# Narrow heads' projections: the next tile's rows are split earlier, and the wait for the memsets moves to the first turn

## The chip, the cores and the metric

One Trainium2 chip, one of its cores. The metric is the device time of one execution in microseconds (us); of the kernel before, three runs are shown. The profile is of one more execution of the same program.

## What is computed

The reference is two layers on 1024 tokens of 256 numbers, all in float32, each sub-layer with a layer norm in front and a residual add behind: a latent attention with 16 wide heads, a mixture of 8 experts with a shared one, a one-head attention, the experts again, then a causal attention of 16 narrow heads (16 numbers each), a gated feed-forward with a Walsh-Hadamard transform, a gated cumulative sum, and that feed-forward again. The part around the change is the narrow attention:

```python
qkv = x @ w_qkv                                   # x: layer norm of the stream, [1024, 256] @ [256, 768]
q, k, v = (qkv[:, :, 0], qkv[:, :, 1], qkv[:, :, 2])
q = q / scale
scores = jnp.einsum('bqhd,bkhd->bhqk', q, k)
scores = jnp.where(causal_mask[None, None], scores, NEG)
attn = jax.nn.softmax(scores, axis=-1)
out = jnp.einsum('bhqk,bkhd->bqhd', attn, v).reshape(b, s, HIDDEN)
return out @ w_out
```

## The kernel before

The kernel runs one stage after the other; each stage is a block in which the five engines have programs of their own, joined by semaphores, and a block ends for all engines together. The change is in `heads_projections` (L1635 to L1809). It makes queries, keys and values of the narrow heads for eight tiles of 128 tokens. It is followed by `head_pairs`, which makes the scores and the softmax, and comes after the second mixture of experts.

A product of two float32 matrices is made in three passes (`split3`, L62): each operand is held as a high part, rounded by a ScalarE copy, and a low part, the difference that VectorE makes. For one tile t the stage does this:

- VectorE normalizes the tile (`ln.vector_scale`, L215). TensorE transposes it into the bank `ps_x` (`rows` of TensorE, L221). ScalarE's `rows` copies the high part (L1736), VectorE's `rows` makes the low part (L1765). There are two buffers for these parts, and one `ps_x`.
- TensorE's `project(t)` makes the values, six matmuls of 256 columns into `ps_v`, and then queries and keys, six matmuls of 512 columns into `ps_qk` (two buffers). It waits for both parts of the tile.
- ScalarE copies the values' high part (L1747), VectorE makes their low part (L1784).
- ScalarE copies the high parts of queries and keys into the staging area `st` (L1752, two instructions), and VectorE makes the low parts there (L1790, two). `st` has one buffer.
- TensorE's `turn(t)` (L1711) transposes `st` with sixteen 128x128 transposes into the four banks of `ps_t`. It waits for the low parts of t and for `keep` of the tile before.
- `keep(t)`: ScalarE copies two of the banks to `qq` (L1741), VectorE the other two to `qk` (L1771).

The order of all of it is written out by hand in the loops over t. TensorE goes project(t), rows(t+1), turn(t-1). ScalarE goes values(t), high parts(t), rows(t+1), keep(t-1). VectorE goes values(t), keep(t-1), low parts(t), rows(t+1), normalize(t+2). Each engine works off its list in that order.

GpSimd fills constants in this stage: three memsets in `st`, three in `vx`, the values' array, and two of 64x2048 in `q_s`, where the next stage keeps its queries (L1800 to L1809). Each counts up the semaphore `filled`, to 8. TensorE waits for all eight ahead of project(0) (L1717). SyncE only starts the load of one small matrix here. The copies of queries into `q_s` by DMA are in the next block (L1877).

In the profile the arrays show by the memory that they share: `f_w_l` holds the weights' and the rows' parts, `f_w2f_l` is `st`, `f_w_h` is `q_s`, `ch_vx` is `vx`.

Of the kernel before, what the change touches and what calls it, by code (L numbers as in the profile page):

```python
# [14 lines left out]
NT = T // P  # L15
# [46 lines left out]
def split3(pe, out, lhs, rhs, start, stop):  # L62


    (lh, ll), (rh, rl) = lhs, rhs
    pe.matmul(out, lh, rh, start=start, stop=False)  # L66
    pe.matmul(out, lh, rl, start=False, stop=False)  # L67
    return pe.matmul(out, ll, rh, start=False, stop=stop)  # L68
# [1566 lines left out]
def heads_projections(nc, g, dram):  # L1635
# [3 lines left out]
    with ExitStack() as ctx:  # L1639
# [25 lines left out]
        filled = b.sem("filled")  # L1665
# [13 lines left out]
        @block.sync  # L1679
        def _(sp):  # L1680

            sp.dma_start(g.had[:], dram["had"]).then_inc(g.ffn_loaded, 16)

        @block.tensor
        def _(pe):
            def rows(t):
                if t >= 1:
                    pe.wait_ge(xt_lo, t)
                ln.tensor_transpose(pe, ps_x, t)

            def project(t):
                pe.wait_ge(xt_hi, t + 1)
                pe.wait_ge(xt_lo, t + 1)
                if t >= 2:
                    pe.wait_ge(st_lo, 2 * t - 2)
                if t >= 1:
                    pe.wait_ge(v_lo, t)
                for out, cols, sem in ((ps_v[:, 0:D], slice(2 * D, 3 * D), v_done), (ps_qk[:, t % 2], slice(0, 2 * D), qk_done)):
                    for c in range(KD):
                        cs = slice(c * P, (c + 1) * P)  # L1700
                        mm = split3(pe, out, (xt_h[:, t % 2, cs], xt_l[:, t % 2, cs]), (w_h[:, c, cols], w_l[:, c, cols]),
                                    c == 0, c == KD - 1)
                    mm.then_inc(sem, 1)

            def turn(t):
                pe.wait_ge(st_lo, 2 * t + 2)
                if t >= 1:
                    pe.wait_ge(by_scalar, 2 * t)
                    pe.wait_ge(by_vector, 2 * t)
                for c in range(2 * NP):  # L1710
                    mm = pe.transpose(ps_t[:, c // 4, (c % 4) * P:(c % 4 + 1) * P], st_flat[:, c * P:(c + 1) * P],  # L1711
                                      g.ident[:])
                mm.then_inc(st_t_done, 1)

            rows(0)
            pe.wait_ge(w_lo, 2)
            pe.wait_ge(filled, 8)  # L1717
            for t in range(NT):
                project(t)
                if t + 1 < NT:  # L1720
                    rows(t + 1)
                if t >= 1:
                    turn(t - 1)
            turn(NT - 1)

        @block.scalar
        def _(act):
            act.wait_ge(g.loaded_wqkv, 16)
            for cols, scale in parts:
                act.activation(w_h[:, :, cols], w[:, :, cols], ACT.Copy, scale=scale).then_inc(w_hi, 1)  # L1730

            def rows(t):
                act.wait_ge(ln.xn_read, t + 1)
                if t >= 2:
                    act.wait_ge(qk_done, t - 1)
                act.activation(xt_h[:, t % 2], ps_x[:, 0:KD * P], ACT.Copy).then_inc(xt_hi, 1)  # L1736

            def keep(t):
                act.wait_ge(st_t_done, t + 1)
                for n in range(2):  # L1740
                    act.activation(g.qq[:, 4 * n:4 * n + 4, t * P:(t + 1) * P],  # L1741
                                   ps_t[:, n, :].rearrange("p (k c) -> p k c", c=P), ACT.Copy).then_inc(by_scalar, 1)

            rows(0)
            for t in range(NT):
                act.wait_ge(v_done, t + 1)
                act.activation(g.vx[:, :, t, :, 0:HD], values, ACT.Copy).then_inc(v_hi, 1)  # L1747
                act.wait_ge(qk_done, t + 1)
                if t >= 1:
                    act.wait_ge(st_t_done, t)  # L1750
                for a in range(2):
                    act.activation(HIGH[a], twice[t % 2][a], ACT.Copy).then_inc(st_hi, 1)  # L1752
                if t + 1 < NT:
                    rows(t + 1)
                if t >= 1:
                    keep(t - 1)
            keep(NT - 1)

        @block.vector
        def _(v):  # L1760
            def rows(t):
                v.wait_ge(xt_hi, t + 1)
                if t >= 2:
                    v.wait_ge(qk_done, t - 1)
                v.tensor_tensor(xt_l[:, t % 2], ps_x[:, 0:KD * P], xt_h[:, t % 2].bitcast(F32),  # L1765
                                ALU.subtract).then_inc(xt_lo, 1)

            def keep(t):
                v.wait_ge(st_t_done, t + 1)
                for n in range(2, 4):  # L1770
                    v.tensor_copy(g.qk[:, 4 * n - NP:4 * n + 4 - NP, t * P:(t + 1) * P],  # L1771
                                  ps_t[:, n, :].rearrange("p (k c) -> p k c", c=P)).then_inc(by_vector, 1)

            ln.vector_scale(v, 0)
            ln.vector_last(v)
            ln.vector_scale(v, 1)
            rows(0)
            for n, (cols, scale) in enumerate(parts):
                v.wait_ge(w_hi, n + 1)
                v.scalar_tensor_tensor(w_l[:, :, cols], w[:, :, cols], scale, w_h[:, :, cols].bitcast(F32),  # L1780
                                       ALU.mult, ALU.subtract).then_inc(w_lo, 1)
            for t in range(NT):
                v.wait_ge(v_hi, t + 1)
                v.tensor_tensor(g.vx[:, :, t, :, 2 * HD:3 * HD], values, g.vx[:, :, t, :, 0:HD].bitcast(F32),  # L1784
                                ALU.subtract).then_inc(v_lo, 1)
                if t >= 1:
                    keep(t - 1)
                v.wait_ge(st_hi, 2 * t + 2)
                for a in range(2):
                    v.tensor_tensor(LOW[a], qk[:, t % 2, a], ONE_HIGH[a].bitcast(F32), ALU.subtract).then_inc(st_lo, 1)  # L1790
                if t + 1 < NT:
                    rows(t + 1)
                if t + 2 < NT:
                    ln.vector_scale(v, t + 2)
            keep(NT - 1)
# [1149 lines left out]
```

## Time and profile before

| what | value |
|---|---|
| median of three runs | 1332.3 us (1328.56 to 1333.15) |
| the profiled execution's own time | 1325.59 us |
| its span in the profile | 1323.8 us |
| busy: TensorE, VectorE, ScalarE, GpSimd | 89%, 59%, 53%, 26% of the span |
| mean granted TensorE clock | 0.959 of full |
| the stage of the change, first to last work | 811.3 to 877.7 us |

Times within the profile are counted from the start of the span. A line of the timeline gives the start, the time from that start to the end of the last merged instruction, the engine, the source line, what is written and read, the count, and in brackets how long the engine had been idle before it and what released it.

### The profile page before, as it was taken

The page shows a single profiled execution, that of the slowest core. Times are in us where ns is not written, and L with a number is a line of the kernel's source. Part 1 is how long each engine was busy: PE and PEld are TensorE (multiplying, and loading weights), DVE is VectorE, ACT ScalarE, POOL GpSimd, SP SyncE. Part 2 cuts the span into 40 slices and gives each one's busy share as a digit, 9 for nine tenths or more (in the row PEclk, how much of TensorE's full clock was granted, in tenths as well). Part 3 has the DMA queues.
Part 4 walks back from the last instruction along what each step waited for, and adds up shares of the span by engine and source line. Part 5 has one row for each costly group of instructions (what it writes and reads, how often), then busy time and mean ns, then how long its engine had stood idle before and what let it go on. Part 6 is the DMA issues. An engine that isn't in the chain of part 4 may idle for free. (4 is left out here: it accounts for less than half of the span.)

```text
span 1323.8 us, 22336 instructions
## 1 busy us (share of the span) xinstructions
PE 1174.2 (89%) x7132; PEld 971.5 (73%) x7132; DVE 787.6 (59%) x1875; ACT 702.5 (53%) x1520; POOL 347.6 (26%) x345
## 2 busy tenths in 40 slices
PE   6978999999998899998989996679999995998798
PEld 3535877777777789997879995557777764886587
DVE  3755877777877455654446654457877845336621
ACT  3536767777776254543335553338888884323122
POOL 2632322123300400000000002006676660432023
PEclk9987999999999989999989997989999998998799
DMA  4200000000000500000000000010010200000000
GB/s 155 72 22 4 20 20 4 21 19 16 20 7 12 164 32 0 0 1 1 0 24 1 0 0 3 0 48 17 17 33 17 80 1 26 1 1 11 1 1 32
DMA packets 13101, 29.93 MB, mean 23 GB/s; under 512 B 2480, under 2 KB 8096, under 8 KB 12384
## 3 DMA queue, kind: packets, MB, share of 16 engines
q1 hardware_dynamic: 11792, 27.96, 7.0%
q10 hardware_dynamic: 1232, 0.98, 0.3%
q8 instruction: 44, 0.72, 0.2%
q14 instruction: 33, 0.27, 0.1%
HBM read 23.36 MB, written 1.11 MB: 18 GB/s over the span
## 5 line engine op out<-in xcount | busy, mean ns | idle before, releaser
L911 DVE TENSOR_REDUCE a_negmax<-a_ps_s 128x1 f32<-128x128 f32 (+7 forms) x128 | 95.9, 749 | 52.3 <-PE a_ps_s L765 51.0
L856 ACT ACTIVATE a_pt_h<-a_ps_t 128x512 fp32r<-128x512 f32 (+1 forms) x192 | 86.4, 486 | 56.5 <-PE a_ps_t L774 56.4
L936 DVE TENSOR_TENSOR a_pt_l<-a_ps_t,a_pt_h 128x512 fp32r<-128x512 f32 (+1 forms) x192 | 100.6, 551 | 19.8 <-ACT a_pt_h L856 17.1
L2143 POOL TENSOR_TENSOR f_w2f_l<-g_space,f_w_l 128x512 fp32r<-128x512 f32 x72 | 92.1, 1291 | 62.1 <-ACT g_space L2019 61.6
L2012 ACT ACTIVATE f_w_l<-c_ps_t 128x512 fp32r<-128x512 f32 x144 | 86.1, 598 | 39.7 <-PE c_ps_t L1944 33.0
L844 ACT ACTIVATE g_space<-a_ps_s,a_negmax 128x128 f32<-128x128 f32 (+7 forms) x128 | 95.2, 744 | 16.9 <-DVE a_negmax L911 14.5
L66 PE MATMUL m_ps_b<-m_w_h,m_xt_h 128*128 128x352 f32 (+1 forms) x288 | 99.8, 346 | 2.1 <-DVE m_xt_l L1274 2.1
L774 PE MATMUL a_ps_t<-g_ident,g_space 128*128 128x128 f32 x576 | 85.4, 275 | 15.9 <-DVE a_pt_l L936 15.9
L67 PE MATMUL m_ps_b<-m_w_l,m_xt_h 128*128 128x352 f32 (+1 forms) x288 | 94.9, 329 | 0.0
L68 PE MATMUL m_ps_b<-m_w_h,m_xt_l 128*128 128x352 f32 (+1 forms) x288 | 94.8, 329 | 0.0
L1252 ACT ACTIVATE m_silu<-m_ps_b 128x176 f32<-128x176 f32 x144 | 44.0, 317 | 91.9 <-PE m_ps_b L68 91.4
L1896 PE MATMUL c_ps_s<-c_qk,f_w_h 128*128 128x512 f32 (+1 forms) x192 | 78.3, 413 | 8.4 <-DVE c_part L2054 4.4
L1959 PE MATMUL c_ps_u<-f_w_l,ch_vx 128*128 128x512 f32 (+3 forms) x248 | 81.2, 375 | 2.2 <-POOL f_w2f_l L2143 1.6
L2054 DVE TENSOR_REDUCE c_part<-c_ps_s 128x1 f32<-128x512 f32 (+3 forms) x128 | 72.7, 588 | 15.5 <-PE c_ps_s L1896 8.0
L792 PE MATMUL a_ps_u<-a_pt_h,a_v 128*128 128x256 f32 x320 | 80.8, 287 | 0.6 <-issue 0.4
L66 PE MATMUL a_ps_s<-h_kt_h,a_q_h 128*128 128x512 f32 (+1 forms) x192 | 75.7, 394 | 3.9 <-DVE a_v L973 3.7
L774 PEld LDWEIGHTS a_ps_t<-g_ident,g_space 128*128 128x128 f32 x576 | 61.9, 141 | 18.2 <-issue 9.8
L792 PE MATMUL a_ps_u<-a_pt_l,a_v 128*128 128x256 f32 x320 | 75.1, 281 | 0.0
L1286 DVE SCALAR_TENSOR_TENSOR m_hid<-m_ps_b,m_comb,m_silu 128x176 f32<-128x176 f32 x128 | 49.5, 398 | 41.0 <-ACT m_silu L1252 38.7
L989 POOL TENSOR_TENSOR g_space<-g_neg_half 1x1 f32<-1x1 f32 x63 | 10.8, 185 | 236.6 <-PE a_ps_s L765 149.0
L1942 PE MATMUL c_ps_t<-f_w_h,c_qk 128*128 128x512 f32 (+1 forms) x192 | 71.5, 402 | 0.0
L68 PE MATMUL a_ps_s<-h_kt_h,a_q_l 128*128 128x512 f32 (+1 forms) x192 | 66.9, 349 | 0.0
(377 smaller groups left out, 3533.8 us busy)
## 6 DMA issues: line engine op xcount, KB each, us to landing
a_wh<-wh SPq DMA_DIRECT2D x8, 576.0 KB, 3.7
g_space<-a_rows SPq DMA_DIRECT2D x16, 256.0 KB, 3.8
f_w_h<-c_qq SPq DMA_DIRECT2D x14, 256.0 KB, 3.6
g_space<-w SPq DMA_DIRECT2D x8, 397.0 KB, 4.9
c_qq<-w SPq DMA_DIRECT2D x1, 2048.0 KB, 8.5
mr_w_raw<-w SPq DMA_DIRECT2D x1, 1536.0 KB, 9.2
g_X<-x SPq DMA_DIRECT2D x1, 1024.0 KB, 5.5
g_space<-wb SPq DMA_DIRECT2D x1, 1024.0 KB, 4.7
```

Of the source, the lines that this page charges most:

```text
L66: pe.matmul(out, lh, rh, start=start, stop=False)
L67: pe.matmul(out, lh, rl, start=False, stop=False)
L68: return pe.matmul(out, ll, rh, start=False, stop=stop)
L774: mm = pe.transpose(ps_t[:, lt.slot(s, job), (k - k0) * P:(k - k0 + 1) * P], p[:, i % lt.SLOTS_P, k * P:(k + 1) * P], g.ident[:])
L792: mm = pe.matmul(ps_u[:, u % 2, cols], v3[:, k, head:head + 2, :], part[:, lt.row(u) + k, cols], start=(k == 0 and part is pt_h), stop=(k ...
L844: act.activation(p[:, i % lt.SLOTS_P, 0:(q + 1) * P], ps_s[:, i % 2].rearrange("p a c -> p (a c)")[:, 0:(q + 1) * P], ACT.Exp, bias=negmax ...
L856: act.activation(pt_h[:, lt.row(u) + k0:lt.row(u) + k1, i % 2 * P:(i % 2 + 1) * P], ps_t[:, lt.slot(s, job), 0:(k1 - k0) * P].rearrange("p ...
L911: v.tensor_reduce(negmax[:, i % lt.SLOTS_P:i % lt.SLOTS_P + 1], ps_s[:, i % 2].rearrange("p a c -> p (a c)")[:, 0:(q + 1) * P], AX, ALU.ma ...
L936: v.tensor_tensor(pt_l[at], ps_t[:, lt.slot(s, job), 0:(k1 - k0) * P].rearrange("p (k c) -> p k c", c=P), pt_h[at].bitcast(F32), ALU.subtr ...
L1959: mm = pe.matmul(ps_u[:, u % 2, 512 - size:512], g.vx[:, n, k].rearrange("p h c -> p (h c)"), half[r % nj.SLOTS_P][:, col:col + size], sta ...
L2012: act.activation(p_h[t % nj.SLOTS_P], bank, ACT.Exp).then_inc(high_done, 1)
L2143: pool.tensor_tensor(p_l[t % nj.SLOTS_P], p_f[:, nj.low_index[t] % nj.SLOTS_F, :], p_h[t % nj.SLOTS_P].bitcast(F32), ALU.subtract).then_in ...
```

## The change

In TensorE's list the wait for all eight memsets goes from ahead of project(0) to iteration t = 1, behind project(1) and rows(2) and ahead of turn(0). In ScalarE's list rows(t+1) goes from behind the high parts of t to a place ahead of them, right behind the values. In VectorE's list rows(t+1) goes from behind the low parts of t to a place right behind the values and ahead of keep(t-1). The normalization of t+2 stays where it is. The number of instructions on ScalarE, VectorE and TensorE is the same.

```diff
@@ TensorE
             rows(0)
             pe.wait_ge(w_lo, 2)
-            pe.wait_ge(filled, 8)
             for t in range(NT):
                 project(t)
                 if t + 1 < NT:
                     rows(t + 1)
+                if t == 1:
+                    pe.wait_ge(filled, 8)
                 if t >= 1:
                     turn(t - 1)
@@ ScalarE
                 act.activation(g.vx[:, :, t, :, 0:HD], values, ACT.Copy).then_inc(v_hi, 1)
+                if t + 1 < NT:
+                    rows(t + 1)
                 act.wait_ge(qk_done, t + 1)
                 if t >= 1:
                     act.wait_ge(st_t_done, t)
                 for a in range(2):
                     act.activation(HIGH[a], twice[t % 2][a], ACT.Copy).then_inc(st_hi, 1)
-                if t + 1 < NT:
-                    rows(t + 1)
                 if t >= 1:
                     keep(t - 1)
@@ VectorE
                                 ALU.subtract).then_inc(v_lo, 1)
+                if t + 1 < NT:
+                    rows(t + 1)
                 if t >= 1:
                     keep(t - 1)
                 v.wait_ge(st_hi, 2 * t + 2)
                 for a in range(2):
                     v.tensor_tensor(LOW[a], qk[:, t % 2, a], ONE_HIGH[a].bitcast(F32), ALU.subtract).then_inc(st_lo, 1)
-                if t + 1 < NT:
-                    rows(t + 1)
                 if t + 2 < NT:
                     ln.vector_scale(v, t + 2)
```

## Rows read from the trace of the kernel before

**Rows 1.** Waits, 810 to 882 us: who waited, us in total, times, longest.

```profile
DVE c_qk L1771 <- PE c_ps_t L1711: 19.6, 8, 2.5
...
PE c_ps_v L66 <- ACT f_w_l L1736: 16.4, 7, 2.4
...
PE c_ps_v L66 <- POOL f_w_h L1809: 8.9, 1, 8.9
```

**Rows 2.** Timeline of TensorE, first tiles, one middle tile, the end.

```profile
821.20 0.55 PE L66 MATMUL c_ps_v<-f_w_l 128*128 128x256 f32 x1 [8.93 <-POOL f_w_h L1809]
...
825.18 0.63 PE L221 MATMUL c_ps_x<-g_ident,c_ln_xn 128*128 128x128 f32 x2
827.72 0.36 PE L66 MATMUL c_ps_v<-f_w_l 128*128 128x256 f32 x1 [1.91 <-ACT f_w_l L1736]
...
829.90 0.38 PE L221 MATMUL c_ps_x<-g_ident,c_ln_xn 128*128 128x128 f32 x2
830.12 1.91 PE L1711 MATMUL c_ps_t<-g_ident,f_w2f_l 128*128 128x128 f32 x16
...
836.85 1.91 PE L1711 MATMUL c_ps_t<-g_ident,f_w2f_l 128*128 128x128 f32 x16
841.18 0.36 PE L66 MATMUL c_ps_v<-f_w_l 128*128 128x256 f32 x1 [2.42 <-ACT f_w_l L1736]
...
870.27 1.91 PE L1711 MATMUL c_ps_t<-g_ident,f_w2f_l 128*128 128x128 f32 x16
874.43 1.94 PE L1711 MATMUL c_ps_t<-g_ident,f_w2f_l 128*128 128x128 f32 x16 [2.26 <-ACT c_qq L1741]
```

**Rows 3.** Timeline of VectorE, the beginning and one middle tile.

```profile
813.22 0.42 DVE L1765 TENSOR_TENSOR f_w_l<-c_ps_x,f_w_l 128x256 fp32r<-128x256 f32 x1 [0.38 <-ACT f_w_l L1736]
813.56 1.82 DVE L1780 SCALAR_TENSOR_TENSOR f_w_l<-g_space,f_w_l 128x512 fp32r<-128x512 f32 x2
...
838.79 1.29 DVE L1771 CAST c_qk<-c_ps_t 128x512 fp32r<-128x512 f32 x2 [2.51 <-PE c_ps_t L1711]
840.00 0.75 DVE L1790 TENSOR_TENSOR f_w2f_l<-c_ps_qk,f_w2f_l 128x256 fp32r<-128x256 f32 x2
840.66 0.41 DVE L1765 TENSOR_TENSOR f_w_l<-c_ps_x,f_w_l 128x256 fp32r<-128x256 f32 x1
840.99 0.41 DVE L215 TENSOR_SCALAR c_ln_xn<-g_X,g_mean_var,g_rstd 128x256 f32<-128x256 f32 x1
```

**Rows 4.** Timeline of ScalarE, the first tile and one middle tile.

```profile
825.42 1.08 ACT L1752 ACTIVATE f_w2f_l<-c_ps_qk 128x512 fp32r<-128x512 f32 x2 [2.17 <-PE c_ps_qk L68]
...
838.86 1.09 ACT L1752 ACTIVATE f_w2f_l<-c_ps_qk 128x512 fp32r<-128x512 f32 x2 [3.03 <-PE c_ps_t L1711]
839.83 0.39 ACT L1736 ACTIVATE f_w_l<-c_ps_x 128x256 fp32r<-128x256 f32 x1
840.09 1.11 ACT L1741 ACTIVATE c_qq<-c_ps_t 128x512 fp32r<-128x512 f32 x2
842.16 0.38 ACT L1747 ACTIVATE ch_vx<-c_ps_v 128x256 fp32r<-128x256 f32 x1 [0.97 <-PE c_ps_v L68]
```

**Rows 5.** Timeline of GpSimd: the large memsets of the stage.

```profile
813.89 1.74 POOL L1805 MEMSET ch_vx<- 128x1920 f32 x1
815.59 1.80 POOL L1806 MEMSET ch_vx<- 128x2048 f32 x1
817.44 3.65 POOL L1809 MEMSET f_w_h<- 64x2048 f32 x2
```

**Rows 6.** Busy time by stretch: length, PE, PEld, DVE, ACT, POOL, granted clock, DMA.

```profile
812.00:813.00 1.00, 0.27 (x2) 0.03 (x1) 0.76 (x5) 1.00 (x2) 0.41 (x1) 0.76 0.22 66
...
826.00:827.00 1.00, 0.00 (x0) 0.00 (x0) 0.47 (x2) 0.78 (x3) 0.00 (x0) 0.91 0.00 0
...
880.00:881.00 1.00, 0.84 (x4) 0.45 (x4) 0.77 (x3) 0.36 (x1) 0.00 (x0) 0.89 0.87 213
...
896.00:906.00 10.00, 9.71 (x53) 7.10 (x52) 7.58 (x15) 8.23 (x16) 6.97 (x6) 0.91 0.00 1
```

## The prediction

> **What bounds the kernel now.** TensorE is the busiest engine of the page, so the first question is where it stands still in this stage. The view of waits has three rows that matter [rows 1]. TensorE waited 8.9 us once, for the last memset. It waited seven times, 16.4 us in total, for the parts of the next tile's rows; ScalarE is named there, though VectorE comes later. VectorE waited 19.6 us for the turns. So in the middle tiles the two wait on each other in a ring, while neither is full.
>
> The timelines give the ring. Call the end of a turn T; for the turn that starts at 836.85, T = 836.85 + 1.91 = 838.76 [rows 2]. VectorE starts `keep` at 838.79, then makes the low parts (840.00), the rows' low part (840.66 to 841.07), and the normalization (840.99 to 841.40) [rows 3]. TensorE starts the next project at 841.18, 0.11 after the rows' low part [rows 2]. It then needs 829.90 - 827.72 = 2.18 for project and 830.12 - 829.90 = 0.22 for the rows, and turns for 1.91. Sum from T: 2.42 + 2.18 + 0.22 + 1.91 = 6.73, and the turns do start 836.85 - 830.12 = 6.73 apart. Five such periods lead from the first turn to the sixth; turn(6) starts at 870.27, 6.52 after turn(5), as tile 8 does not exist.
>
> **Part 1: the wait for the memsets.** Now project(0) starts at 821.20, 0.11 after the last memset ends (817.44 + 3.65 = 821.09) [rows 2, 5]. Without that wait it needs the weights' low parts, which end at 813.56 + 1.82 = 815.38 [rows 3], so it starts at 815.48: 5.72 earlier. It runs at half clock in both: the granted clock fell in the slice from 812 to 813 (0.76), before either start [rows 6], and in the row of 821.20 to 825.18 project(0) takes 3.98 against 2.18 later [rows 2]. The new wait stands ahead of turn(0). The memsets end at 821.09 as before, and turn(0) comes at 823.5 (below), so 2.4 us of slack hide it; behind it in TensorE's list stands everything else, so had the memsets lasted longer than that, each us would be paid. The 5.6 us of memsets left at 815.5 would have to take 43% longer. They run now beside ScalarE and VectorE work of tile 0. The row with neighbours says little changes: the memset of 1920 columns, beside L1780, took 1.74 (0.91 ns a column), the ones of 2048 with nobody beside 1.8 each (0.88) [rows 5]. I take 0, with ends of 0 and 0.1 (four long ones by 0.03), all inside the slack.
>
> Would memsets slow VectorE in turn? Its rows' low part beside memsets took 0.42, alone 0.41 [rows 3]; I take nothing, with an end of one memset, 1.8. The Trainium skill (SBUF — State Buffer, Who interferes with whom) says that GpSimd and VectorE share one port pair that is locked for a whole instruction, which by the long memset would be that 1.8; but it exempts VectorE instructions with one input in SBUF, as those of tile 0 here are, and the row agrees.
>
> **Part 2: the start of the pipeline.** With the new lists: project(0) 815.48 to 819.46 at half clock, rows(1) on TensorE 0.63 to 820.09 [rows 2]. ScalarE's rows(1) takes 0.39, VectorE's 0.41, with some 0.06 to 0.11 per handover: 821.04. TensorE starts project(1) at 821.14. The high parts of tile 0 now come behind rows(1) on ScalarE, from 820.5 to 821.6, and the low parts from 821.6 to 822.35, normalize(2) to 822.7 [rows 3, 4]. If the clock is full again by 821.1, project(1) ends at 823.32, rows(2) at 823.54, turn(0) runs 823.54 to 825.45. Before it ended at 830.12 + 1.91 = 832.03. Gain up to here 6.6 (5.7 of it part 1). On the clock: before, it rose in the slice of 826, 4.9 us after project(0) began, with TensorE at work nearly without a break [rows 2, 6]. 4.9 us after 815.48 is 820.4. The new gap between rows(1) and project(1), 1.05, could put that off; ends: project(1) and turn(0) wholly at half clock, 1.80 + 0.2 + 1.7 = 3.7 lost, or nothing. I take nothing, being nearest to the row.
>
> **Part 3: the steady state.** In the new lists rows(t+1) is split during the turn, long before T, so project(t+1) follows the turn without a gap. In the trace the last matmul's end overlaps the next start: two transposes last 0.38 in their row, and what follows starts 0.22 after them [rows 2]; so project(t+1) starts at T - 0.16. It wants rows(t+2) at T - 0.16 + 2.18 = T + 2.02. There a wait stays that the diff does not move: rows(t+2) needs normalize(t+2), and this stands last in VectorE's list. From T: keep and both low parts as before end at 840.75 - 838.76 = 1.99; the normalization takes the place of the rows' low part, and ends at 841.07 - 838.76 = T + 2.31; with 0.10 of handover TensorE starts rows(t+2) at T + 2.41, stands 0.4 still, and turn(t), queued behind it, starts at T + 2.63 and ends at T + 4.54. The other conditions of that turn are earlier: low parts T + 2.0, ScalarE's keep at T + 2.17 (two high parts 1.09, two keeps 1.11, less overlap), as the last turn shows, which starts 874.43 - 872.18 = 2.25 after T and names ScalarE's keep [rows 2, 4]. What follows on ScalarE, values (0.38) and rows (0.39), and on VectorE, values and rows (0.4 each), ends by T + 3.8, before the next project asks at T + 4.4. So no list is full: the period is 4.54 in place of 6.73, 2.19 saved. That holds for five periods: 10.95. The sixth, to the end of turn(6), has no rows and no normalization; ScalarE's keep bounds it, 2.25 + 1.91 = 4.16, where it was 6.52: 2.36 saved. From turn(6) to the end nothing changes (high parts, keep, turn(7), keep).
>
> Does TensorE really stand behind the waiting rows? The Trainium skill (TensorE: Matmul & The Clock Gate, The mechanism) says matmuls start in program order while weight loads may be pulled ahead. By the first half of that the period is 4.54; if turn(t) could slip ahead of the rows as well, it would be the 4.16 of rival 1. The sum takes the order of the program, which every row of the timelines keeps.
>
> **Sum.** 6.6 + 10.95 + 2.36 = 19.9 us. The stage ends for all engines together, and the next starts with copies of this one's results; its DMAs are issued in its own block. All of the 19.9 therefore moves the end. Own time of the profiled execution: 1325.59 - 19.9 = 1305.7 us. It lay 6.7 below the median of the runs shown; the same gain from the median gives 1332.3 - 19.9 = 1312.4 us.
>
> **Unknown around it.** The next stage begins at half clock: it fell within 880 to 881 and was back within 896 to 906 [rows 6], about 17 us. Moved 20 us earlier, this and later dips may come out some us longer or shorter, in which TensorE does half the work: 2 us to either side.
>
> **Rivals.**
> 1. The normalization is no bound (it comes earlier than I work out, or the turn isn't held by it). Then ScalarE's keep bounds at 4.16 a period: 5 x 0.38 = 1.9 more, 1310.5. For it: only 0.4 us stands between. Against: VectorE's rows are back to back from T.
> 2. The clock is still half in project(1) and turn(0), because of the new gap: up to 3.7 less, so 1312.4 to 1316.1, say 1315. For it: two gaps of TensorE in a row at the start. Against: the old start had a gap of 1.91 at 825.8 and the clock rose beside it [rows 2, 6].
> 3. The reordering gives nothing, as turn(t) meets another wait (low parts late because ScalarE's rows stand ahead of the high parts). Then only part 1 counts: 1332.3 - 5.7 = 1326.6. For it: in the first tile this does happen, 0.9 us. Against: from tile 1 on ScalarE was idle 3.03 us ahead of the high parts [rows 4], and rows fit in.
> 4. Slower: the dip of the clock behind the stage. The next stage keeps TensorE between half and nine tenths busy there, and it was given full clock back only after 17 us. If the shifted stage leaves it at half clock on and on, each 2 us of it cost about 1. It eats the gain from 40 us more, 57 instead of 17, and makes the kernel 0.3% slower from about 65: 1337. Against: the later stretches were back within the slice shown, with TensorE at 9.7 of 10 [rows 6].
>
> **Chances.** Forecast 0.66 (1308 to 1317 by itself, with 2 of clock and the scatter of the runs, -3.7 to +0.9 around the median); rival 1 0.10; rival 2 0.12; rival 3 0.06; rival 4 0.03; what remains, no change because the gain is taken back by half of rival 4, 0.03. The range goes from 1304 (rival 1 with a good clock and a fast median) to 1322 (rival 2 with 3 us of clock and 3 us of scatter); outside lie rivals 3 and 4 and some tails. 0.3% is 4 us, about what a measurement of this kernel can tell from none. Faster: forecast and rivals 1 to 3, with a little off for 3: 0.93; same 0.04; slower 0.03.
>
> **What would show it.** Right: TensorE's first values' matmul at about 815.5; turn(0) at about 823.5, waiting for no memset; turns 4.5 apart; ahead of the rows' transposes (L221) a wait of 0.3 to 0.5 for L215, six times or so, and no wait any more for L1736 from tile 2 on; turn(7) 2.25 after turn(6) ends; the stage ending near 857.8. Wrong: turns 4.2 apart (rival 1), or over 5; half clock in the slice after 821.1 (rival 2); GpSimd named ahead of turn(0); a stretch of half clock over 25 us behind the stage (rival 4).

## The result, and the profile after

The changed kernel takes 1310.28 us in the median of four runs (1307.46 to 1323.9), the kernel before 1332.72 in the median of four (1328.56 to 1334.26). The ratio is 0.9854, 95% interval 0.9805 to 0.9904. 1312.4 was predicted. The gain is 22.4 us by the medians and 19.5 by the ratio. The slowest of the four, 1323.9, is not explained: its mean granted clock, 0.957, is above that of the profiled one. The profiled execution took 1312.62 us, with a span of 1310.9, a mean granted clock of 0.954 and 90% busy on TensorE.

The waits between 810 and 864 us (who waited, us in total, times, longest). They answer to [rows 1]: of 16.4 us for the rows' parts 1.0 is left, of 8.9 for the memsets none, of 19.6 for the turns 9.0. The wait of TensorE's L221 for the normalization, once 2.4 us before (for the first tile), is now there six times with 4.1 in total.

```profile
DVE c_qk L1772 <- PE c_ps_t L1711: 9.0, 8, 2.2
...
PE c_ps_x L221 <- DVE c_ln_xn L215: 4.1, 6, 2.4
...
PE c_ps_v L66 <- DVE f_w_l L1781: 2.9, 1, 2.9
...
PE c_ps_v L66 <- ACT f_w_l L1737: 1.0, 1, 1.0
```

TensorE's timeline, to be laid beside [rows 2]. The first values start at 815.25 and wait for the weights' low parts. The second turn and the third are 4.61 apart, and between them the rows' transposes (L221) stand 0.35 us for the normalization.

```profile
811.65 0.69 PE L221 MATMUL c_ps_x<-g_ident,c_ln_xn 128*128 128x128 f32 x2 [2.35 <-DVE c_ln_xn L215]
815.25 0.58 PE L66 MATMUL c_ps_v<-f_w_l 128*128 128x256 f32 x1 [2.91 <-DVE f_w_l L1781]
...
818.86 0.38 PE L221 MATMUL c_ps_x<-g_ident,c_ln_xn 128*128 128x128 f32 x2
820.22 0.36 PE L66 MATMUL c_ps_v<-f_w_l 128*128 128x256 f32 x1 [0.98 <-ACT f_w_l L1737]
...
822.62 1.91 PE L1711 MATMUL c_ps_t<-g_ident,f_w2f_l 128*128 128x128 f32 x16
...
827.23 1.91 PE L1711 MATMUL c_ps_t<-g_ident,f_w2f_l 128*128 128x128 f32 x16
828.89 0.36 PE L66 MATMUL c_ps_v<-f_w_l 128*128 128x256 f32 x1
...
831.60 0.41 PE L221 MATMUL c_ps_x<-g_ident,c_ln_xn 128*128 128x128 f32 x2 [0.35 <-DVE c_ln_xn L215]
831.84 1.91 PE L1711 MATMUL c_ps_t<-g_ident,f_w2f_l 128*128 128x128 f32 x16
...
849.85 1.94 PE L1711 MATMUL c_ps_t<-g_ident,f_w2f_l 128*128 128x128 f32 x16 [0.16 <-issue]
854.05 1.94 PE L1711 MATMUL c_ps_t<-g_ident,f_w2f_l 128*128 128x128 f32 x16 [2.26 <-ACT c_qq L1742]
858.71 0.33 PE L1897 MATMUL c_ps_s<-c_qk,f_w_h 128*128 128x128 f32 x1 [2.73 <-ACT f_w_h L2039]
```

VectorE in the same period, beside [rows 3]: keep and low parts follow the turn as before, and behind them now stands the normalization, where the rows' low part stood.

```profile
829.18 1.29 DVE L1772 CAST c_qk<-c_ps_t 128x512 fp32r<-128x512 f32 x2 [0.91 <-PE c_ps_t L1711]
830.38 0.74 DVE L1793 TENSOR_TENSOR f_w2f_l<-c_ps_qk,f_w2f_l 128x256 fp32r<-128x256 f32 x2
831.04 0.41 DVE L215 TENSOR_SCALAR c_ln_xn<-g_X,g_mean_var,g_rstd 128x256 f32<-128x256 f32 x1
831.61 0.42 DVE L1785 TENSOR_TENSOR ch_vx<-c_ps_v,ch_vx 128x256 fp32r<-128x256 f32 x1 [0.16 <-ACT ch_vx L1748]
```

I measure the stage from its first transpose to the first scores matmul behind it: here 858.71 - 811.65 = 47.06 us, before 879.11 - 811.83 = 67.28. It gained 20.2 us. The two profiled executions are only 1325.59 - 1312.62 = 13.0 apart. Most of the difference is in the output stage behind the head pairs (`heads_output`), which the change does not touch. It took 26.1 us in the profile of before and 32.6 in this one. Busy time by stretch, in its loop over tiles, before and then after (length; busy time and count of PE, PEld, DVE, ACT and POOL; granted clock; share and GB/s of DMA):

```profile
1098.00:1114.00 16.00, 10.31 (x49) 6.81 (x47) 10.71 (x30) 7.59 (x17) 0.00 (x0) 1.00 0.00 0
```

```profile
1084.00:1101.00 17.00, 13.17 (x34) 8.71 (x34) 9.43 (x29) 4.51 (x10) 0.00 (x0) 0.52 0.00 0
```

The granted clock is full in the one (2.4 GHz) and at or near half in the other (1.2 GHz; the mean is 0.52). Each tile then takes 3.25 us in place of 2.15, as the starts of the transposes show, two tiles of after at half clock:

```profile
1087.54 0.69 PE L2186 MATMUL c_ps_t<-g_ident,c_on 128*128 128x128 f32 x2 [0.85 <-DVE c_on L2228]
1088.03 1.91 PE L2194 MATMUL c_ps_y<-c_w,c_ot 128*128 128x256 f32 x4
1090.79 0.69 PE L2186 MATMUL c_ps_t<-g_ident,c_on 128*128 128x128 f32 x2 [0.85 <-DVE c_on L2228]
```

and two of before:

```profile
1105.39 0.44 PE L2185 MATMUL c_ps_t<-g_ident,c_on 128*128 128x128 f32 x2 [0.85 <-DVE c_on L2227]
1105.66 1.03 PE L2193 MATMUL c_ps_y<-c_w,c_ot 128*128 128x256 f32 x4
1107.54 0.44 PE L2185 MATMUL c_ps_t<-g_ident,c_on 128*128 128x128 f32 x2 [0.85 <-DVE c_on L2227]
```

TensorE's idle 0.85 a tile is the same in both; the matmuls are what got longer.

### The profile page after: what moved, and what is told of

Same layout as the page of the kernel before. It is cut to its first block and busy times, and to the rows that moved or that the text cites. A ratio compares the mean times of both kernels' runs of the same rounds, so it can differ in the third digit from the quotient of the medians.

```text
span 1310.9 us, 22336 instructions
## 1 busy us (share of the span) xinstructions
PE 1181.7 (90%) x7132; PEld 976.4 (74%) x7132; DVE 787.0 (60%) x1875; ACT 702.2 (54%) x1520; POOL 348.0 (27%) x345
## 5 line engine op out<-in xcount | busy, mean ns | idle before, releaser
L936 DVE TENSOR_TENSOR a_pt_l<-a_ps_t,a_pt_h 128x512 fp32r<-128x512 f32 (+1 forms) x192 | 100.5, 550 | 19.9 <-ACT a_pt_h L856 17.1
```

The lines of the kernel that those rows point to most:

```text
L936: v.tensor_tensor(pt_l[at], ps_t[:, lt.slot(s, job), 0:(k1 - k0) * P].rearrange("p (k c) -> p k c", c=P), pt_h[at].bitcast(F32), ALU.subtr ...
```

## The experiments

Each set of kernels ran on one chip beside the kernel before, whose median was 1332.21, 1332.65 and 1333.51 us in the three sets. "Stage" is the stage of the change, measured as above; "output stage" is from its first matmul to the first transpose of the feed-forward. A median of one set is compared with kernels of the same set.

**One part alone: the wait.** On top of the kernel before, only TensorE's list:

```diff
             pe.wait_ge(w_lo, 2)
-            pe.wait_ge(filled, 8)
...
+                if t == 1:
+                    pe.wait_ge(filled, 8)
```

> Only the wait for the memsets is moved; the order on ScalarE and VectorE is the old one. Measure in the profile: the stage, from its first transpose to the first scores matmul behind it (before 67.3 us, changed kernel 47.1). Theory (the two parts add up, each keeps its own ring): project(0) starts 5.7 earlier at half clock, turns stay 6.73 apart, stage 61.6 us, time 5 to 6 us under the kernel before. Rival (the wait alone gains nothing, since the first tiles then only wait longer for the rows): stage 66 to 67. Rival (a part of the first gain goes to a longer stretch of half clock): stage 63 to 65.

Measured: 1323.4 us, ratio 0.9946 (0.9925 to 0.9967), which is 7.2 us by the ratio and 8.8 by the medians; stage 64.3. 5 to 6 us were expected; the interval of the ratio allows 4.4 to 10.0. The turns are 6.73 apart wherever the clock is full, but the stage gained 3.0 in this profile and not 5.7. The rival of the half clock holds for it: the clock rose in time for project(1), fell in the middle of it, and fell once more in a later project; the two periods that a dip reaches into are 6.93 and 8.11 long. The later one, by stretch:

```profile
850.00:851.00 1.00, 0.18 (x1) 0.21 (x2) 1.00 (x4) 0.84 (x2) 0.00 (x0) 0.73 0.00 0
851.00:852.00 1.00, 1.00 (x5) 1.00 (x6) 0.04 (x1) 0.00 (x0) 0.00 (x0) 0.50 0.00 0
852.00:853.00 1.00, 1.00 (x5) 0.90 (x4) 0.10 (x1) 0.39 (x1) 0.00 (x0) 0.50 0.00 0
```

The old ring keeps TensorE busy for 4.31 of 6.73 us (64%), and in three of the six profiles with that ring the clock drops within it.

**One part alone: the order.** The changed kernel with the wait for all memsets back ahead of project(0):

```diff
             pe.wait_ge(w_lo, 2)
+            pe.wait_ge(filled, 8)
             for t in range(NT):
...
-                if t == 1:
-                    pe.wait_ge(filled, 8)
```

> Only the order on ScalarE and VectorE is new; TensorE waits for all memsets ahead of project(0) as before. Theory: project(0) at 821.2 of the old trace's time, turns 4.61 apart from the second on, stage 53.4 us (67.3 - 5 x 2.12 - 2.4 - 0.9), time some 13 to 14 us under the kernel before. Rival (the order works only with the earlier start): turns over 5 apart, stage over 57.

Measured: 1318.67 us, ratio 0.9900 (0.9866 to 0.9934); stage 53.25; turns 4.61 apart. 53.4 was expected, the rival of over 57 is out. The time is 13.5 under the kernel before by the medians, as expected. The order is worth 14.0 us of the stage by itself, and does not need the earlier start.

```profile
823.67 0.69 PE L221 MATMUL c_ps_x<-g_ident,c_ln_xn 128*128 128x128 f32 x2 [2.35 <-DVE c_ln_xn L215]
833.04 0.55 PE L66 MATMUL c_ps_v<-f_w_l 128*128 128x256 f32 x1 [8.68 <-POOL f_w_h L1809]
...
859.27 1.91 PE L1711 MATMUL c_ps_t<-g_ident,f_w2f_l 128*128 128x128 f32 x16
...
863.88 1.91 PE L1711 MATMUL c_ps_t<-g_ident,f_w2f_l 128*128 128x128 f32 x16
...
876.92 0.33 PE L1896 MATMUL c_ps_s<-c_qk,f_w_h 128*128 128x128 f32 x1 [2.73 <-ACT f_w_h L2038]
```

**The changed kernel with the normalization moved as well.**

```diff
                 if t + 1 < NT:
                     rows(t + 1)
+                if t + 2 < NT:
+                    ln.vector_scale(v, t + 2)
                 if t >= 1:
                     keep(t - 1)
...
-                if t + 2 < NT:
-                    ln.vector_scale(v, t + 2)
```

> The changed kernel, and the normalization of t+2 on VectorE goes from behind the low parts to right behind rows(t+1), ahead of keep(t-1). Theory (in the changed kernel the normalization holds TensorE 0.35 us a tile, and behind it stands ScalarE's keep): turns 4.15 to 4.2 apart in place of 4.61, no wait for the normalization ahead of the rows' transposes, stage 47.1 - 5 x 0.43 = 44.9 us, time some 2 us under the changed kernel. Rival (the handover to TensorE is what costs, not the place on VectorE): turns stay 4.6 apart, stage 47. Rival (VectorE's work ahead of the turn's end gets too long, and keep starts late): over 4.6 apart, stage over 47.

Measured: 1308.43 us, ratio 0.9818 (0.9793 to 0.9843). The turns are 4.20 apart, and the wait of L221 for L215 is gone from the steady state. So it was the normalization's place on VectorE that held TensorE, and behind it stands ScalarE's keep at 4.2, as worked out. That the time is 2 us under the changed kernel, as expected, is not shown: the changed kernel was not in this set, and the two ratios overlap. And the stage took 46.25 and not 44.9: the clock fell within the last turn, which took 3.19 in place of 1.94.

```profile
853.45 1.94 PE L1711 MATMUL c_ps_t<-g_ident,f_w2f_l 128*128 128x128 f32 x16 [0.18 <-issue]
857.65 3.19 PE L1711 MATMUL c_ps_t<-g_ident,f_w2f_l 128*128 128x128 f32 x16 [2.26 <-ACT c_qq L1742]
```

**ScalarE's order alone.** The changed kernel, with VectorE's rows back behind the low parts:

```diff
@@ VectorE
-                if t + 1 < NT:
-                    rows(t + 1)
                 if t >= 1:
                     keep(t - 1)
...
+                if t + 1 < NT:
+                    rows(t + 1)
                 if t + 2 < NT:
                     ln.vector_scale(v, t + 2)
```

> The changed kernel, but VectorE keeps its old order (rows behind the low parts); only ScalarE's rows and the wait are moved. The view of waits of the kernel before names ScalarE's rows as what TensorE waited for. Theory (the ring ran through VectorE: keep, low parts, rows' low part; ScalarE is named wrongly): turns stay 6.7 apart, stage 61 to 62.5 us as with the wait alone, and TensorE's wait is now for VectorE's rows. Rival (ScalarE was the one that was late): turns 4.6 to 5 apart, stage 47 to 50.

Measured: 1323.2 us, ratio 0.9938 (0.9919 to 0.9958), the same as the wait alone; turns 6.73 apart; stage 63.3 where 61 to 62.5 was expected, with a dip of the clock in project(1) as with the wait alone. ScalarE has the rows' high part ready 1.3 us before the turn ends (846.41 + 0.38 = 846.79 against 846.21 + 1.91 = 848.12), and it gains nothing; TensorE starts at 850.54, 0.10 after VectorE's low part. So the row of the waits of before that named ScalarE [rows 1] named the wrong engine, and with ScalarE early the same 2.42 us a tile is put down to "issue", which is wrong as well: the wait for VectorE's rows that was expected is there by the times alone. VectorE's move without ScalarE's was not run. TensorE, ScalarE, VectorE, TensorE:

```profile
846.21 1.91 PE L1711 MATMUL c_ps_t<-g_ident,f_w2f_l 128*128 128x128 f32 x16
```

```profile
846.41 0.38 ACT L1737 ACTIVATE f_w_l<-c_ps_x 128x256 fp32r<-128x256 f32 x1 [1.22 <-PE c_ps_x L221]
```

```profile
849.36 0.75 DVE L1791 TENSOR_TENSOR f_w2f_l<-c_ps_qk,f_w2f_l 128x256 fp32r<-128x256 f32 x2
850.03 0.41 DVE L1766 TENSOR_TENSOR f_w_l<-c_ps_x,f_w_l 128x256 fp32r<-128x256 f32 x1
```

```profile
850.54 0.36 PE L66 MATMUL c_ps_v<-f_w_l 128*128 128x256 f32 x1 [2.42 <-issue]
```

**The changed kernel again.**

> The changed kernel once more, for its spread. Theory (the stage of the change always gains about 20 us; what differs from run to run is how long TensorE stands at half clock in later stages, above all in the output stage behind the pairs, which took 26.0 us in the profile of before and 32.6 in the changed kernel's): stage 47 to 49 us, output stage anywhere from 26 to 33, median 1308 to 1314, spread over 8 us. Rival (the change itself lengthens the output stage): output stage 32 to 33 again, no run under 1309.

Measured: 1307.46 us (1304.79 to 1314.18), ratio 0.9814 (0.9783 to 0.9845); stage 47.04; the profiled execution took 1314.18, with the output stage again at 32.6, as the rival had it. But three of the six executions are under 1309 (1304.79, 1305.8 and 1305.9), which the rival excludes. That the quicker ones ran that stage at full clock is not shown, since only one execution of a set is profiled. In the five profiles with 31.3 us or more in the output stage, the profiled execution is the slowest of its set four times.

**A filler for TensorE in the output stage.** Seven times, ahead of each pass of the loop but the first, three matmuls into a bank that nobody reads any more; no result depends on them. The added wait makes sure that ScalarE has read that bank.

```diff
             pe.wait_ge(w_loaded, 16)
+            pe.wait_ge(had_kept, 4)
             for t in range(NT):
+                if t >= 1:
+                    for _ in range(3):
+                        pe.matmul(ps_f[:, 0, 0:P], g.had[:], g.had[:], start=True, stop=True)
```

> The changed kernel with three extra 128-column matmuls of a constant matrix ahead of each turn of tiles 2 to 7 and of the last two projections in the output stage behind the pairs, into a bank that nobody reads any more; they only fill TensorE's idle 0.85 us a tile. Theory (the half clock there comes of TensorE's low load, and costs 5 to 7 us when it comes): output stage 26 to 27.5 us, no half clock within its loop, median 2 to 5 us under the changed kernel of the same chip, spread smaller. Rival (half clock there has nothing to do with the load): output stage as often 32 as without. Rival (the filler lengthens each tile): output stage 29 to 30 at full clock, time equal or 2 us worse.

Measured: 1305.05 us (1304.34 to 1309.05), ratio 0.9792 (0.9767 to 0.9816), 2.4 under the changed kernel of the same chip by the medians, with ratios that overlap; spread 4.7 against 9.4. The output stage took 27.2; its loop ran at full clock, with TensorE 90% busy, although the clock had mostly been at half in the five us ahead:

```profile
1075.00:1080.00 5.00, 5.00 (x14) 4.02 (x14) 1.37 (x3) 1.41 (x3) 0.00 (x0) 0.58 0.19 52
1080.00:1097.00 17.00, 15.33 (x93) 12.86 (x91) 11.16 (x32) 7.97 (x18) 0.00 (x0) 1.00 0.00 1
```

The fillers don't lengthen a tile at full clock: the transposes (L2186) still start 2.15 apart. What the stage takes over 26.0 with the filler lies mostly ahead of the loop: from the first matmul to the first of these transposes it is 5.8 us here (5.6 to 6.5 with the filler, 4.9 in the three profiles of before).

**Both, and the early normalization again.**

> The early normalization and the filler together. Theory: both gains add, stage of the change 45 us (46.3 with a stretch of half clock in the last turn), output stage 26 to 27.5, median 1303 to 1307, under both kernels. Rival: the clock takes one of them back elsewhere, 1308 to 1312.

> The early normalization once more, beside the changed kernel on the same chip. Theory: turns 4.2 apart as before, and without a stretch of half clock in the stage 45 us; median 1 to 3 us under the changed kernel. Rival (no gain over the changed kernel, what the turns save is lost to the clock): medians within 1 us.

Measured for both together: 1306.25 us (1300.42 to 1312.93), ratio 0.9801 (0.9768 to 0.9834), stage 46.2, output stage 28.0: no better than the filler alone. The median is within the 1303 to 1307 expected, the output stage over its 27.5; the last turn took 3.21, as in the first run of the early normalization. For the early normalization alone: 1315.37 us (1309.15 to 1321.89), ratio 0.9855 (0.9823 to 0.9887), some 8 over the changed kernel of the same chip where 1 to 3 under it was expected. Its turns are again 4.20 apart; but the stage took 48.15 where 45 was expected. In the profiled execution the clock was half through project(1), so turn(0) came 13.3 us after the first transpose and not 11.0, and the head pairs and the output stage took 216.6 and 32.6 us. So it is worse than the changed kernel on the one chip where both ran, and about as good by the ratios of two different sets. That the 2.1 us saved in the turns are taken back by the clock fits both profiles, but why it should lose more than it saves stays open.

**The kernel before with the filler, the changed one with it, and before twice more.** The edit is the same seven times three matmuls.

> The kernel before, with the same filler matmuls in the output stage and nothing else. Theory (the profiled execution of before ran that stage at full clock, 26.0 us, and lay 6.7 us under the median because most of its executions run it at half clock, some 32.6): with the filler the median falls 4 to 6 us under the kernel before, to 1326 to 1329, and the output stage takes 27 to 28. Rival (before runs it at full clock anyway, and the half clock there is something that the changed kernel brought): no gain, median 1331 to 1334.

> The changed kernel with the filler once more, on the same chip as the kernel before with it. With the output stage alike in both, the difference of the two medians is the change by itself. Theory: 20 us, plus or minus 2 (stage 67.3 against 47.1). Rival (some of it is given back to the clock elsewhere, in the pairs' first part): 15 to 17.

> The kernel before, one more profile. Theory (two states of the output stage in this kernel too): either 26 to 27.6 us there and a time of 1325 to 1328, or 31 to 33 and a time of 1331 to 1334. Rival: 26 there whatever the time.

> The same as the run ahead of it, for a second profile: the output stage at 26 to 27.6 us goes with 1325 to 1328, at 31 to 33 with 1331 to 1334.

Measured: before with filler 1329.37 us, ratio 0.9967 (0.9947 to 0.9988), output stage 27.0; so the filler gains 4.1 us by the medians without the change. That the kernel before too has executions at half clock in the output stage follows only indirectly, as no profile caught one. Of 17 executions of before in this set, eight took 1336.56 us or more, all with a mean granted clock of 0.951 or 0.952; of the twelve with the filler none took over 1334.67 or had under 0.954. So the kernel before also has executions with more half clock, and a filler in the output stage takes them away, there or behind it. Changed with filler 1307.64 us, ratio 0.9803 (0.9766 to 0.9840), stage 47.04, output stage 27.5. With that stage alike, the change is worth 1329.37 - 1307.64 = 21.7 us, in the range of 18 to 22 that was expected; by the means of these runs it is 22.5, give or take 4, so the rival of 15 to 17 is out.

The two profiles of before don't bear the pairing out that I expected. One took 1325.0 with the output stage at 26.0, as expected; the other 1329.61, with 26.1; that is the rival, 26 whatever the time. There the time went elsewhere: in the stage of the change the clock was half at the end of project(1) and in the first half of turn(0), and again for most of project(2). The first two turns are 840.22 - 831.07 = 9.15 apart, the stage 70.5 us long.

```profile
831.07 2.79 PE L1711 MATMUL c_ps_t<-g_ident,f_w2f_l 128*128 128x128 f32 x16
836.28 0.55 PE L66 MATMUL c_ps_v<-f_w_l 128*128 128x256 f32 x1 [2.42 <-ACT f_w_l L1736]
...
840.22 1.91 PE L1711 MATMUL c_ps_t<-g_ident,f_w2f_l 128*128 128x128 f32 x16
```

## Why the prediction was right, step by step

- **The wait for the memsets** was said to bring project(0) 5.7 us forward, at half clock, with 2.4 us of slack. Measured from the first transpose, it starts 3.60 after it in place of 9.37: 5.8. The memsets keep their length (3.66 against 3.65 for the last two) and end at 820.93, so 1.7 of slack was left before turn(0) at 822.62.
- **The start of the pipeline** was put at 6.6 in all, and gave 7.3 (turn(0) 10.97 after the first transpose, against 18.29). Of the 0.7 more, 0.6 is the clock: it rose within project(0) already, so that this took 3.61 and not 3.98, and rows(1) 0.38 and not 0.63. The prediction took the rise 4.9 us behind the start of project(0) from the one row of before; here it came at about 818.4, 3.1 us behind. So that the clock was full for project(1) came out as said, but the time given for it did not carry over. Rival 2 did not come about in this profile nor in three more of the changed kernel with or without filler (stages of 47.0, 47.3, 47.0). It did, in part, with the wait alone and with ScalarE's order alone, and for all but the end of project(1) in the second run of the early normalization, where turn(0) came 2.3 later. It comes in some executions and not in others, with a size inside the 3.7 given.
- **The steady state** was worked out at 4.54 with TensorE held 0.4 by the normalization, six times. It was 4.61 and 0.35, five times by the timeline. The 0.07 is in the handovers: the normalization ends at T + 2.31 as said, but the transposes start 0.15 and not 0.10 after it, and turn(t) 0.24 after them and not 0.22. Five periods gave 10.6 against 10.95, the sixth 2.34 against 2.36.
- **The rest of the stage** stayed as it was: 8.84 before and 8.86 after from turn(6) to the scores. Sum 7.32 + 10.58 + 2.34 - 0.02 = 20.2, against 19.9.
- **All of it moves the end**: by the medians 22.4 us, and 21.7 with the output stage held alike. By the two profiled executions only 13.0 of 20.2, and here the prediction was off: it forecast 1305.7 for the profiled execution's own time, and 1312.62 was measured. The step that failed is the paragraph on the unknown around it, "2 us to either side". The clock's stretches outside the stage cost 6.5 us in one stage alone. The prediction read rows only of the dip behind the stage, and put the later ones at the same 2 us without looking at the output stage, whose loop keeps TensorE 10.31 us of 16 busy (64%) and ran at either clock. The dip behind the stage was even shorter (granted clock at half for some 10 us from 859.3, before 17), but another of 10 us, from 1067.8 on, reached from the end of the head pairs into the output stage; the head pairs took 214.7 against 213.9 us. So 20.2 - 6.5 - 0.8 = 12.9 accounts for the 13.0.
- **The step from profile to median** gave the right number, and that was partly luck. The profiled execution of before was taken to be 6.7 under its median for no reason of the change's, so the clock's part was taken to be the same in both medians; nothing had been worked out for that. The four runs alone, by the interval of the ratio, allow a gain of 12.8 to 26.0 us; the filler pair, 22.5 give or take 4, is the sharper test, and it agrees. What the 6.7 consist of is open in the main: the filler takes 4.1 off the median of before, and one profile of before lost 3.2 in the stage of the change itself (70.5 against 67.3).

Rival 1 is out for this change, as the normalization did hold TensorE, 0.35 a tile; its period came only with one more edit (the early normalization). Rival 3 is refuted by the order alone (14.0 us of the stage), rival 4 did not occur: the head pairs never took more than 2.7 us over the 213.9 of before in any of the profiles.

The page of the Trainium skill on SBUF (SBUF — State Buffer, Who interferes with whom) exempts from contention with GpSimd a VectorE instruction with at most one input in SBUF, as long as it is outside the two-port modes, a condition that the prediction left out. The trace agrees: VectorE's values' low part took 0.42 under a memset and 0.42 again after the last one had ended at 820.93.

```profile
817.36 0.42 DVE L1785 TENSOR_TENSOR ch_vx<-c_ps_v,ch_vx 128x256 fp32r<-128x256 f32 x1 [2.16 <-ACT ch_vx L1748]
...
821.67 0.42 DVE L1785 TENSOR_TENSOR ch_vx<-c_ps_v,ch_vx 128x256 fp32r<-128x256 f32 x1
```

```profile
817.27 3.66 POOL L1810 MEMSET f_w_h<- 64x2048 f32 x2
```

The page of the Trainium skill on TensorE (TensorE: Matmul & The Clock Gate, The mechanism) has matmuls in program order. The trace agrees: turn(t) never passed the waiting rows, and the period did not come down from 4.61 to 4.20 until the rows no longer waited.

## What to carry to other kernels

When two engines wait on each other in turn, follow the ring by start and end times and ask of every instruction in it whether it needs to be behind the one ahead; here one VectorE instruction a tile, moved from behind the turn to ahead of it together with the ScalarE copy that feeds it, was worth 14 of 67 us, and ScalarE's move alone, which the view of waits pointed to, nothing. Ask as well what the vacated place will be filled with: the next instruction in the list became the new limit, 0.35 us a tile. A wait for constants belongs ahead of their first reader; here that move brought the first project 5.8 us forward.

The output stage's loop, which leaves TensorE idle a third of the time, ran at full clock in some executions and at half in others, and one profile doesn't tell which is usual; compare stage by stage before a difference of two profiled executions is put down to a change.

## What had not been expected of the hardware

- Without the filler the same output stage took 26.0 to 26.1 us in four profiles, 27.6 in one, and 31.3 to 32.6 in five, by the clock granted in it (TensorE some 64% busy in its loop at full clock). With TensorE kept some 90% busy by the filler it took 27.0 to 28.0 in four of four, with its loop at full clock. Extra work for TensorE made the kernel before 4.1 us faster (ratio 0.9967, 0.9947 to 0.9988); the 2.4 us on the changed kernel are within the scatter.
- Within a stage with a period of 6.73 us and TensorE at 64%, the clock fell for a project or two in three of the six profiles with that period, at 1.7 to 3.2 us a profile (stages of 64.3 and 63.3 where 61.6 was due, 70.5 where 67.3).
- The fastest version by the median is the changed kernel with the filler, 1305.05 us, ratio 0.9792 (0.9767 to 0.9816), and 0.9803 (0.9766 to 0.9840) in the third set. Beside the changed kernel's 0.9814 (0.9783 to 0.9845) that is not clear of it, though its spread was half in the set where both ran.
